# A state-space mixer's unit with its work reordered on TensorE, ScalarE and VectorE

### Which function is being tuned?

```python
proj = einsum('btd,od->bto', x, W_in)            # gate, raw value, dt and k of each head
value = silu(conv(raw_value)); dt, kd = ...      # A = exp(A_log), 32 heads, 32 states
bc = einsum('bti,oi->bto', value, W_bc).reshape(B, T, H, 4, N)
bc = bc / (sqrt(sum(bc * bc, axis=-1, keepdims=True)) + EPS)
Bz, Bx, Cz, Cx = bc[..., 0:4, :]
def step((z, s), t):
    S = 1 / (1 + dt * kd + dt * dt * A)
    z = S * (z - dt * A * s + dt * Bz * u_t)
    s = s + dt * z + dt * Bx * u_t
    return (z, s), Cz @ z + Cx @ s
y = (scan(step) + skip * value) * silu(gate)
x = x + einsum('bti,oi->bto', y, W_out)
```

### What was edited?

On TensorE, quarter 0's projection 0 goes ahead of the transposes; the first half of the sums goes ahead of projection 2; projections 2 and 3 stand together, and the second half of the sums follows the states. On ScalarE, projection 0 of quarter 0 goes ahead of the copies of the transposes, and the scaling of the coefficients goes from the end of quarter 0 to quarter 1, behind the copies of the states. On VectorE, the factors inside a read-out are made two operations earlier, the residual of the unit before goes ahead of quarter 1's read-out, and quarter 0's mask ahead of quarter 2's inputs.

```diff
 # TensorE
                     un, gn = (u, GP - 1) if gp == 0 else (u + 1, gp - 1)
                     more = un < NU
+                    if gp == 0:
+                        projected(un, gn, 0)
                     inputs_turned(u, gp)
                     if more:
-                        projected(un, gn, 0)
+                        if gp > 0:
+                            projected(un, gn, 0)
                         projected(un, gn, 1)
                     if gp == 0 and u > 0:
                         outputs(u - 1)
                     causal_products(u, gp)
                     if more:
+                        summed(un, gn, 0)
                         projected(un, gn, 2)
-                        summed(un, gn, 0)
+                        projected(un, gn, 3)
                     mixed_states(u, gp)
                     if more:
-                        projected(un, gn, 3)
+                        summed(un, gn, 1)
                     next_states(u, gp)
-                    if more:
-                        summed(un, gn, 1)
                     mixed_values(u, gp)
 # ScalarE
+                    if gp == 0:
+                        if u > 0:
+                            act.wait_ge(y_full, GP * u)
+                        projected(un, gn, 0)
                     inputs_turned(u, gp)
                     if more:
-                        projected(un, gn, 0)
+                        if gp > 0:
+                            projected(un, gn, 0)
                         projected(un, gn, 1)
                     states(u, gp)
                     if u + 1 < NU:
+                        if gp == 1:
+                            coefs(u + 1)
                         if gp == 2:
                             decays(u + 1)
...
                         norms(un, gn)
-                    if gp == 0 and u + 1 < NU:
-                        coefs(u + 1)
 # VectorE, in read_out
                     scaled.append(mark(V.tensor_tensor(bc[:, gp, 2:4, i, :], bc[:, gp, 2:4, i, :], fc[:, :, i], ALU.mult)))
+                if between is not None:
+                    factors(between)
                 for i in range(2):
                     need(scaled[i])
                     V.tensor_tensor(split(fc[:, :, i]), rows(0, 1, 2 * gp + i), twice(bc[:, gp, 2, i, :]), ALU.mult)
-                if between is not None:
-                    factors(between)
 # VectorE, the unit
                 inputs(u, 1)
-                read_out(u, 1)
                 if u > 0:
                     residual(u - 1)
+                read_out(u, 1)
+                mask(u, 0)
                 inputs(u, 2)
-                mask(u, 0)
                 read_out(u, 2, n0 + 3)
                 post(u, 0, n0 + 3)
```

### Where does the old version spend its time?

One profiled execution on the slowest core, in us unless ns is written; L12 is line 12 of the kernel. 1 busy time (PEld: TensorE's weight loads), 2 busy tenths in 40 slices (PEclk: granted clock), 3 DMA queues, 4 the chain that ended last, 5 costly groups with the idle time before them and its releaser, 6 DMA issues. The chain is left out here.

```text
span 2933.6 us, 88712 instructions
## 1 busy us (share of the span) xinstructions
PE 2668.6 (91%) x37140; PEld 2054.2 (70%) x37140; DVE 2012.2 (69%) x6608; ACT 998.0 (34%) x2109; POOL 266.0 (9%) x213
## 2 busy tenths in 40 slices
PE   7955999999999999999999999789989999999996
PEld 3434787887887888887788788533335667888885
DVE  8647999999999999999999999655656200111111
ACT  4633333433333343333334333133324212333332
POOL 0000000000000000000000000000000660434342
PEclk9977999999999999999999999879998999999999
DMA  8873444354244425424442542300006322777777
GB/s 283 233 208 101 106 109 106 73 132 112 72 113 109 114 65 134 115 73 106 111 113 63 139 108 69 108 20 1 1 1 235 107 96 89 208 197 208 200 203 215
DMA packets 250899, 356.09 MB, mean 121 GB/s; under 512 B 71195, under 2 KB 173612, under 8 KB 241836
## 3 DMA queue, kind: packets, MB, share of 16 engines
q1 hardware_dynamic: 230092, 325.64, 39.7%
q0 software_dynamic: 20448, 25.29, 4.0%
HBM read 263.04 MB, written 89.60 MB: 120 GB/s over the span
## 5 line engine op out<-in xcount | busy, mean ns | idle before, releaser
L680 PE MATMUL ring<-valt,wbc 128*128 128x256 f32 x4096 | 937.4, 385 | 29.2 <-DMA valt<-valt_scratch 28.3
L680 PEld LDWEIGHTS ring<-valt,wbc 128*128 128x128 f32 x4096 | 771.0, 192 | 138.3 <-issue 30.7
L843 ACT COPY bc<-ring 128x512 f32<-128x512 f32 x256 | 150.0, 586 | 956.9 <-PE ring L680 956.9
L1005 DVE TENSOR_TENSOR uu<-phi,coef 128x64 f32<-128x64 f32 x1748 | 306.0, 214 | 4.9 <-issue 0.2
L2244 DVE TENSOR_SCALAR f_yr<-fp_y,f_meta 128x256 f32<-128x256 f32 x110 | 48.8, 480 | 378.3 <-PE fp_y L2031 378.3
L1011 DVE TENSOR_TENSOR phi<-phi,uu 128x64 f32<-128x64 f32 x1748 | 305.1, 214 | 0.1
L2022 PE MATMUL fp_h<-f_xrt,f_w 128*128 128x256 f32 (+1 forms) x992 | 202.5, 358 | 14.7 <-DMA f_b<-in_b_dram 13.9
L2031 PE MATMUL fp_y<-f_w,f_hT 128*128 128x256 f32 x880 | 207.4, 388 | 9.3 <-ACT f_hT L2105 3.1
L2105 ACT ACTIVATE f_hT<-fp_h,f_b 128x256 f32<-128x256 f32 (+1 forms) x248 | 111.4, 449 | 306.0 <-PE fp_h L2022 302.7
L1901 POOL COPY f_xn<-f_gk 128x32 f32<-128x32 f32 x3 | 0.7, 242 | 2290.0 <-DVE f_rowid L2222 2286.8
L1916 POOL DMA_INDIRECT out_dram<-f_yr,f_meta x110 | 170.8, 1553 | 340.3 <-DVE f_yr L2244 230.1
(11 more groups left out here) (249 smaller groups left out, 3881.0 us busy)
## 6 DMA issues: line engine op xcount, KB each, us to landing
f_w<-in_W_dram SPq DMA_DIRECT2D x128, 512.0 KB, 4.3
coef<-par_scratch SPq DMA_DIRECT2D x128, 256.0 KB, 6.2
fb<-fac_scratch SPq DMA_DIRECT2D x256, 128.0 KB, 3.0
fc<-fac_scratch SPq DMA_DIRECT2D x256, 128.0 KB
vtok_scratch<-p_vtok SPq DMA_DIRECT2D x32, 512.0 KB, 7.9
dub<-vtok_scratch SPq DMA_DIRECT2D x16, 1024.0 KB, 6.1
pinv<-par_scratch SPq DMA_DIRECT2D x64, 256.0 KB, 4.7
xg_scratch<-f_fill SPq DMA_DIRECT2D x16, 903.0 KB, 14.7
```

Of the source, the lines that this page charges most:

```text
L680: mm = pe.matmul(ring[:, p % 2, v * UT:(v + 1) * UT], wbc[:, k, g, first + v, :], valt[:, u % 2, k, :], start=(k == 0), stop=(k == 3))
L843: nc.scalar.copy(bc[:, gp, first:first + 2, i // 2, :], o).then_inc(bc_ready, 1)
L1005: made[k] = mark(V.tensor_tensor(uu[:, :, k].rearrange("p i (g b) -> p i g b", b=B), phi[:, t, ::-1, k, :].rearrange("p i (g b) -> p i g b ...
```

### What were the times without the change?

| | |
|---|---|
| time, median of 3 runs | 2938.17 us (2931.70 to 2944.97) |
| the profiled execution: own time, span | 2935.39 us, 2933.6 us |
| TensorE matmul busy, of the span | 2668.6 us, 91% |
| VectorE busy | 2012.2 us, 69% |
| ScalarE busy | 998.0 us, 34% |
| mean granted TensorE clock | 0.964 |
| one steady mixer unit (1022.35 to 1124.69 us) | 102.34 us |
| DMA share and rate in that unit | 0.39, 102 GB/s |

### Faster or slower?

Run time went up by 1.0%.

| | before | after |
|---|---|---|
| time, median | 2938.17 us | 2968.32 us (2963.32 to 2970.75) |
| ratio, 95% interval | | 1.010 (1.0074 to 1.0126) |
| the profiled execution: own time, span | 2935.39, 2933.6 us | 2968.41, 2966.6 us |
| mean granted TensorE clock | 0.964 | 0.957 |
| mean of 15 mixer units, from one quarter 0's states to the next | 102.7 us | 104.8 us |

A forecast was written before the change was run, and what follows sets the result against it. The prediction took a ring through TensorE and VectorE to set the pace, VectorE after the change. Saving 1.57 plus about 1.2 us per unit over some 15 units, about 40 us, gave 2898 us, range 2880 to 2926.

The forecast's parts named there:

- The residual one read-out earlier frees the states of quarter 0: On TensorE, the 3.03 us that quarter 0's states wait for VectorE's residual should go.
- The two times that the forecast gives for the residual: VectorE's residual in the unit read: about 1015.7 us instead of 1021.6, called one read-out, some 6.6 us, earlier.
- The waits of the second sums for the squares vanish: On TensorE, the 0.48 us waits before the second sums vanish, but VectorE is by then the limit.
- The norms no longer hold VectorE, and the factors come back earlier: VectorE, per unit: the 1.57 us norms wait goes; factors return near 1038 to 1039 us, not 1041.0, leaving 1.2 to 2.
- VectorE becomes the limit: Mixer units after the change: VectorE sets the pace, and TensorE stands a few microseconds before the output projection instead.
- The sum: Mixer: 1.57 plus about 1.2 us per unit, 2.7 us over some 15 units, about 40 us or 1.4% gained.
- The way to a slower end that was named: Half-clock outputs delay VectorE's residual, factor store queues behind coefficient loads: 1 to 2 us more per unit, 2960 us; slower 0.05.

### Why was the prediction wrong?

The forecast was 2898 us and the time is 2968.32 us, slower than before by 1.0%. The main cause of the loss is one part of the change, shown by undoing it: moving TensorE's projection 3 ahead of the states joined the small matmuls of a quarter into one run of 256 records, and TensorE stops in that run for want of instructions. Such stops rose from 15.5 to 125.6 us over the mixer's 1570 us. With only that part undone (projection 3 and the sums of squares in their old order) the kernel took 2892.06 us (2935.04 us before in the same session) and the stops fell to 17.3 us; with only that part done they were 120.3 us; with the run shifted to other matmuls they moved there; and with 64 small records of the run replaced by 12 larger ones they fell to 35.5 us.

That the stops are waits for instructions is shown by three things. They have no semaphore behind them, and most fall inside rows of like matmuls. Counted in TensorE's instructions, all 67 stand at the same place of a block of 256. And each ends 1.2 to 1.6 us behind the end of a load of kind "instruction", of 16 KB. The same holds for all 249 such stops of the six kernels, within 1.2 to 1.7 us, and leaving out 6656 of TensorE's instructions took away 26 loads, one for 256.

The rates don't meet in the run: 128 small matmuls with their 128 weight loads pass in 1.99 us, while the starts of two instruction loads in the trace were never closer than 3.2 us in any of the six kernels. By these rows, as an estimate, 256 instructions that lie wholly in such a run cost 3.2 minus 2.0, or 1.2 us; the mean stop was 1.9 us. The Trainium skill, in "Runtime: NRT & Kernel Launch", section "Instruction fetch mechanics", says that an engine's instructions are streamed in blocks of 16 KiB, 256 instructions, and that crossing a block is mostly hidden. The trace agrees on the size (4.44 MB in 271 loads); hidden it mostly was in the kernel before (15.5 us of stops) and not after (125.6 us).

Point by point:

- The residual one read-out earlier frees the states of quarter 0. Right: that wait went from 34.1 us to none. (The two times that the forecast gives for the residual lie 5.9 us apart and not the 6.6 us of the read-out, as one is its end and one its start; nothing hangs on it.)
- The waits of the second sums for the squares vanish. Right: 28.2 us to none.
- The norms no longer hold VectorE, and the factors come back earlier, leaving 1.2 to 2 us. Right in size where TensorE has no stops: with projection 3 put back, a unit shows no wait for the norms and 1.17 us at the factors. In the kernel as changed a stop of 3.35 us put off the sums, and the norms cost 0.99 us and the factors 2.03 us again.
- VectorE becomes the limit, and TensorE stands a few microseconds ahead of the output projection. This is the step that failed. It took TensorE's time as the sum of its matmuls and semaphore waits, and put stops without a releaser at nothing. They measured 125.6 us over the 1570 us, and with them TensorE's idle time rose from 93.1 to 130.3 us, although the waits named above were gone. After the change it was VectorE that waited for TensorE: 26.5 us for the output projection in the residual, where there was no such wait before, and 23.5 us for the causal products in the masks. With projection 3 put back the step holds: TensorE waits 18.2 us in 11 times for VectorE ahead of that projection, 1.7 us each and so rather less than forecast.
- The sum, 1.57 us a unit of norms and 1.2 us of factors, some 40 us in all, has no term for the stops. Without them its total came out: with projection 3 put back the mean unit is 99.8 us instead of 102.7, and the kernel gains 43 us. Its two terms did not, so that the total fits is in part luck. Over the stretch the norms' waits fell from 11.8 to 3.3 us, 8.5 where some 24 were forecast, since only ten such waits, 1.2 us each, stood in some fifteen units, and not the 1.57 us of the unit that was read in each. The factors' waits fell from 55.5 to 21.1 us, 34.4 where some 18 were forecast.
- The way to a slower end that was named (outputs at half clock, a factor store behind the coefficient loads) is not what happened. In 15 of 16 units the output projection ran at 0.38 to 0.39 us a record, as before, and in the unit shown the factor store came 7 us behind the end of the coefficient load (1046.68 and 1039.72 us). That its 2960 us lies close to the time is luck.

The trace of before held a hint: a stop of 3.04 us without a releaser inside the sums, and one of 1.13 us inside the states, in the same quarter. The forecast left both aside, and did not ask what kept such stops rare: projection 3, some 3.7 us in 16 records, stood between the small matmuls of a quarter.

Not settled: why some stops are long. The run that was shifted, of 288 small records, cost 60.9 us in all, less than the run of 256, and single stops went from under 1 to over 5 us. In the changed kernel it is not the load itself that grows, at 0.9 to 1.8 us in all 67 stops, but its start that is late. In 32 of the 35 stops under 1.5 us the load starts within 1.1 us of TensorE's entry into the block before; in the ten over 3 us it starts 2.6 to 5.0 us after it, and from that entry to the stop's end data packets kept the DMA engines busy for 57% of the time or more. Whether data loads on the same engines put off an instruction load was not tried.

### What carries over to other kernels?

A large matmul between runs of small ones is also the time in which the next instructions arrive; before small matmuls are moved together, count the instructions in the longest run and compare the rate at which they pass with the rate at which the trace shows instruction loads. Idle time marked "issue" in the middle of a row of like matmuls is the sign of it. And when a change has several parts, a loss in one can hide a gain in the others: here undoing one of them, the order of projection 3 and the sums, turned plus 1.0% into minus 1.4%. The parts need not add up: that one alone cost 0.2%.

### What did the runs show of the hardware?

- All 249 stops of TensorE without a releaser, in six kernels, stand at the same place in a count of its instructions by 256, and each ends 1.2 to 1.7 us behind the end of a 16 KB instruction load.
- 128 small matmuls and their weight loads passed in 1.99 us; instruction loads of 16 KB, 256 instructions, started at least 3.2 us apart.
- In a stop of 3.35 us the granted clock fell to 0.50 (1.2 GHz) and stayed there for some 6 us behind it, in which the next states took 1.11 us instead of 0.74 and the transposes 1.98 us instead of 1.23. Over the 1570 us it stood at 0.50 for 82 us, where it was 48 us before.
- Stops without a releaser reached 5.7 us, longer than the 3.7 us that the whole run of 256 small records takes without one.
